# The biases' share of a rotation as two products of 32 rows, and the two chunks' results in two banks

## The diff under test

The weights `wr` get 32 columns for each chunk where they had 8 (the rest is set to zero once), so that after the turn chunk 0 stands on rows 0 to 31 of `wT` and chunk 1 on rows 32 to 63. The biases' product has 32 rows for each chunk, where it had 128 rows of which all but 8 met zeros. The two biases' products are issued one after the other, then the two products of `moT`. The result of chunk c goes to bank 1 + c, from column 272 on; both were in bank 2. Since bank 1 is also that of the logits, `logits(u)` now waits until `mix_logit(u - 2)` has read its bank, and `rotate(t)` until the logits of tile t + 1 are read. In VectorE's list of tile 1 `mix_logit(0)` moves up, ahead of `logits_out(2)`. The steps of `b2r` become two copies.

```diff
-        b2r = sb("b2r", [P, C, D1])
+        b2r = sb("b2r", [P, D1])
...
-        wr = sb("wr", [P, 2, C, E])
+        wr = sb("wr", [P, 2, C, DH])
...
+        def turned_bank(c):
+            return pa[:, 1 + c, TURNED:TURNED + D1]      # TURNED = C * (D + E)
...
-                g.tensor_tensor(wr[:, u % 2], w1st[:, :, :], w2nd[:, :, :], ALU.add).then_inc(s_w, 1)
+                link.need("wr")
+                g.tensor_tensor(wr[:, u % 2, :, 0:E], w1st[:, :, :], w2nd[:, :, :], ALU.add).then_inc(s_w, 1)
...
-                g.memset(b2r[:, :, :], 0.0).then_inc(s_empty_rows, 1)
+                g.memset(b2r[:, :], 0.0).then_inc(s_empty_rows, 1)
+                link.mark("wr", g.memset(wr[:, :, :, :], 0.0))
...
-                a.activation(wT[0:C * E, :], pa[0:C * E, 3, 0:P], ACT.Copy).then_inc(s_wT, 1)
+                a.activation(wT[0:C * DH, :], pa[0:C * DH, 3, 0:P], ACT.Copy).then_inc(s_wT, 1)
...
-                v.tensor_tensor(b2r[0:C * E, :, :], pa[0:C * E, 2, 256:256 + D1].unsqueeze(1).broadcast_to([C * E, C, D1]),
-                                b2m[0:C * E, :].unsqueeze(2).broadcast_to([C * E, C, D1]), ALU.mult).then_inc(s_rot, 1)
+                for c in range(C):
+                    ins = v.tensor_copy(b2r[DH * c:DH * c + E, :], pa[0:E, 2, 256:256 + D1])
+                ins.then_inc(s_rot, 1)
...
-                turned = pa[:, 2, 0:C * D1].rearrange("p (c n) -> p c n", c=C)
+                turned = pa[:, 1:1 + C, TURNED:TURNED + D1]
...
             expert(1, 2)
             expert(1, 3)
+            mix_logit(0)
             logits_out(2)
             first_peak(2)
...
             first_rank(2)
             first_hot(2)
-            mix_logit(0)
             centred_heads(3)
...
             def logits(u):
                 pe.wait_ge(s_xn_first, u + 1)
                 pe.wait_ge(s_sc, 2 * TILES)
                 after(pe, s_abp, u)
+                after(pe, s_diff, u - 1)
...
             def rotate(t):
                 pe.wait_ge(s_wT, t + 1)
                 pe.wait_ge(s_rot, 2)
                 after(pe, s_diff, t)
+                pe.wait_ge(s_abp, min(t + 2, TILES))
                 for c in range(C):
-                    bank = pa[:, 2, D1 * c:D1 * c + D1]
-                    m.matmul(bank, wT[:, :], b2r[:, c, :], start=True, stop=False)
-                    pe.wait_ge(s_mo, t + 1)
-                    ins = m.matmul(bank, moT[:, P * c:P * c + P], rot[:, :], start=False, stop=True)
+                    rows = slice(DH * c, DH * c + DH)
+                    m.matmul(turned_bank(c), wT[rows, :], b2r[rows, :], start=True, stop=False)
+                pe.wait_ge(s_mo, t + 1)
+                for c in range(C):
+                    ins = m.matmul(turned_bank(c), moT[:, P * c:P * c + P], rot[:, :], start=False, stop=True)
                 ins.then_inc(s_m_ps, 1)
...
-                m.matmul(last_turned(c), wT[:, :], b2r[:, c, :], start=True, stop=False)
+                rows = slice(DH * c, DH * c + DH)
+                m.matmul(last_turned(c), wT[rows, :], b2r[rows, :], start=True, stop=False)
```

More of the change, by code:

```diff
@@ L65 @@
 PLAIN = 4
+TURNED = C * (D + E)
 FIRST = [("ident", P), ("wgr", 3 * 2 * NH), ("bgate", 2 * NH)]
@@ L1763, in rotated_biases @@
                 pe.wait_ge(s_rot, 1)
-                m.matmul(pa[0:C * E, 2, 256:256 + D1], b2t[:, :], rot[:, :],
+                m.matmul(pa[0:E, 2, 256:256 + D1], b2t[:, 0:E], rot[:, :],
                          start=True, stop=True).then_inc(s_rot_ps, 1)
@@ L1790, in weights_t @@
                 pe.wait_ge(s_hc, min(t + 2, TILES))
-                m.transpose(pa[0:C * E, 3, 0:P], wr[:, t % 2].rearrange("p c e -> p (c e)"),
+                m.transpose(pa[0:C * DH, 3, 0:P], wr[:, t % 2].rearrange("p c e -> p (c e)"),
                             ident[:, :]).then_inc(s_wT_ps, 1)
```

## The program it belongs to

```
x = x + mlstm(layernorm(x), ctx, ctx)      # gated attention, 4 heads of 32
y = layernorm(x)
xn = layernorm(y) * gamma + beta
abel   = gelu(xn @ abel_w + abel_b)
logits = xn @ moe_gate_w + moe_gate_b      # top 2 of 8 experts, softmax over the two
h   = gelu(xn @ ew1[e] + eb1[e])           # 128 -> 256, all 8 experts
eo  = h @ ew2[e] + eb2[e]                  # 256 -> 128
moe = sum_e w_dense[:, e] * eo[e]
for i in range(3): moe = moe @ expm(gens[i])           # "the rotation"
gate = sigmoid(concat(abel, moe) @ gc_w + gc_b)
out  = x + y + abel * (1 - gate) + moe * gate
```

## Baseline

| | |
|---|---|
| time, median of 3 runs | 107.8 us (107.32 to 108.5) |
| the profiled execution's own time | 107.44 us |
| its span on the slowest core, of 104.1 to 105.7 us | 105.7 us |
| TensorE busy | 99.4 us (94%) |
| VectorE busy | 74.7 us (71%) |
| ScalarE busy | 56.8 us (54%) |
| TensorE busy from 61 to 100 us | 39.00 of 39.00 us, granted clock 1.00 |
| granted clock from 22 to 29 us | 0.50 in six of seven windows of 1 us, 0.58 in the first |

### Its profile

One profiled execution on the slowest core, in us unless ns is written; L12 is line 12 of the kernel. 1 busy time (PEld: TensorE's weight loads), 2 busy tenths in 40 slices (PEclk: granted clock), 3 DMA queues, 4 the chain that ended last, 5 costly groups with the idle time before them and its releaser, 6 DMA issues. The chain is left out here.

```text
span 105.7 us, 2795 instructions; the slowest of 8 cores (104.1 to 105.7 us)
## 1 busy us (share of the span) xinstructions
PE 99.4 (94%) x920; PEld 93.0 (88%) x920; DVE 74.7 (71%) x312; ACT 56.8 (54%) x158; POOL 35.5 (34%) x81
## 2 busy tenths in 40 slices
PE   6989899989999999999999999999999999999940
PEld 6988798879658999999999899999999999999930
DVE  0657994999898977779977664995665775523950
ACT  4016715757968755267456619465719548345340
POOL 1370050002000594428264494265679003400000
PEclk9999999965599999999999999999999999999997
DMA  2889999810000000000000000000100001000101
GB/s 61 188 155 245 289 280 290 352 65 0 3 0 0 0 6 0 0 0 9 0 0 6 3 0 0 0 0 0 59 0 3 0 0 53 3 0 0 49 7 50
DMA packets 2478, 5.75 MB, mean 54 GB/s; under 512 B 352, under 2 KB 1440, under 8 KB 2208
## 3 DMA queue, kind: packets, MB, share of 16 engines
q1 hardware_dynamic: 2464, 5.57, 18.7%
HBM read 5.05 MB, written 0.52 MB: 53 GB/s over the span
## 5 line engine op out<-in xcount | busy, mean ns | idle before, releaser
L751 ACT ACTIVATE hT<-pb,prm 128x256 f32<-128x256 f32 x64 | 27.6, 470 | 16.0 <-PE pb L1812 11.7
L1826 PE MATMUL pb<-w2s,hT 128*128 128x128 f32 x252 | 33.2, 275 | 0.0
L1826 PEld LDWEIGHTS pb<-w2s,hT 128*128 128x128 f32 x252 | 30.8, 191 | 0.3 <-issue 0.2
L1291 DVE SCALAR_TENSOR_TENSOR acc<-pb,wr,acc 128x128 f32<-128x128 f32 x55 | 16.7, 345 | 11.8 <-PE pb L1826 11.7
L1810 PE MATMUL pb<-xnh,w1l 128*128 128x256 f32 x56 | 18.6, 333 | 0.0
L1812 PE MATMUL pb<-xnh,w1h 128*128 128x256 f32 x56 | 15.6, 279 | 0.0
L1811 PE MATMUL pb<-xnl,w1h 128*128 128x256 f32 x56 | 15.6, 279 | 0.0
L1810 PEld LDWEIGHTS pb<-xnh,w1l 128*128 128x128 f32 x56 | 10.6, 189 | 0.2
L1811 PEld LDWEIGHTS pb<-xnl,w1h 128*128 128x128 f32 x56 | 10.6, 190 | 0.0
L1812 PEld LDWEIGHTS pb<-xnh,w1h 128*128 128x128 f32 x56 | 10.5, 187 | 0.0
L1736 PE MATMUL pb<-warm 128*128 128x128 f32 x46 | 8.7, 341 | 1.0 <-DVE warm L1342 1.0
(11 more groups left out here) (224 smaller groups left out, 219.7 us busy)
## 6 DMA issues: line engine op xcount, KB each, us to landing
w1f<-in_w SPq DMA_DIRECT2D x1, 1024.0 KB, 12.6
w2s<-in_w SPq DMA_DIRECT2D x1, 1024.0 KB, 15.1
vbd<-in_ctx_v SPq DMA_DIRECT2D x1, 792.0 KB, 14.3
xs<-in_x SPq DMA_DIRECT2D x1, 384.0 KB, 4.5
gmat<-in_gens SPq DMA_DIRECT2D x1, 384.0 KB, 6.1
cT<-in_ctx_t SPq DMA_DIRECT2D x1, 384.0 KB, 9.2
out<-res SPq DMA_DIRECT2D x3, 128.0 KB, 1.9
prm<-in_params SPq DMA_DIRECT2D x1, 287.0 KB, 13.3
```

What stands on the lines that cost most here:

```text
L751: a.activation(hT[:, e % 2, f, :], pb[:, f, 0:T], ACT.Gelu, bias=b1[:, HF * e + f:HF * e + f + 1]).then_inc(s_h, 1)
L1291: ins = v.scalar_tensor_tensor(out=acc[:, par, c, :], in0=product, scalar=weight, in1=acc[:, par, c, :], op0=ALU.mult, op1=ALU.add)
L1826: ins = m.matmul(output_bank(t, e, c), hT[:, e % 2, f, P * c:P * c + P], w2s[:, HF * e + f, :], start=(f == 0), stop=(f == HF - 1))
```

## A guess before measuring

TensorE was taken to bound the kernel from 61 to 100 us; plus 1.15 us of wait at logits(2), minus 0.45 for the rotations of tiles 1 and 2, gave plus 0.7: 108.5 us, range 107.3 to 110.2.

## On the chip

Run time went up by 2.0%.

The changed kernel takes 110.34 us, the kernel before in the same set of runs 108.14 us: a ratio of 1.020, with a 95% interval of 1.016 to 1.024. It is slower by about 2.2 us. The forecast was 108.5 us, with a range up to 110.2. One of the changed kernel's six runs took 124.5 us, with the granted clock of four of its cores between 0.81 and 0.89; such slower runs, which the other kernels have too, are left out of the ratios and of the means over runs, but not of the medians.

What follows compares the result with a forecast made beforehand.

Steps and rivals of the forecast that it cites:

- TensorE bounds this part: From 61 to 100 us TensorE is busy every microsecond at full clock, so savings or waits there move the end one for one.
- the new wait: Logits(2) waits for mix_logit(0) behind expert 3 of tile 1, then diff; TensorE goes on near 65.2 us, 1.15 us later.
- the first saving: The 0.22 us saved by the biases' pair in the rotation before logits(2); already counted in the 1.15 us.
- tile 3's logits don't wait: At logits(3), 81.18 us, no wait: diff of tile 1 starts at 80.23 and ends half a microsecond before.
- the slow branch of the forecast: The hole of over a microsecond may make TensorE's clock fall to half again, bringing 110 us or more.
- the row form as a saving of 0.67 us: In three dense-stretch rotations, 32-row products overlap, so the biases' pair costs what one does: 0.22 us less per rotation.
- the forecast of +0.7 us: Whole change: plus 1.15 us for the wait, minus 0.45 for the rotations of tiles 1 and 2, giving 108.5 us.
- the last tile's pair as hidden: In the last tile's rotation the biases' pair doesn't count, as the turns behind it wait for VectorE's last sums.
- The best case: The wait at logits(2) is mostly hidden, diff coming sooner or the stall absorbed; only savings stay, 107.2 us.

## Review

### Why the prediction was wrong

The change made the kernel slower, 110.34 against 108.14 us (ratio 1.020, 1.016 to 1.024), for two reasons that the runs set apart: TensorE waits in front of tile 2's logits, the products that now share a bank with tile 0's rotated sums, until VectorE has read that bank, and this step of VectorE stands behind an expert's sum (1.49 us, the main cause); and the biases' products of 32 rows cost more than the products of 128 rows that they replace (0.57 us). With both undone and the two banks, wider weights and copies kept, the ratio was 1.0025 (0.998 to 1.007), and the stretch from the transposition of tile 0's sums to the last result, which all eight cores run in the same time, took 47.19 us, where it was 47.20 before the change and 49.25 after.

- **Right: TensorE bounds this part.** The forecast took from it that every wait there moves the end one for one. Of the 2.2 us, 2.05 appear as added length behind 55 us. Nothing that TensorE lost in its hole was won back later.
- **Right: the new wait, a little too small.** The forecast had logits(2) wait for `mix_logit(0)` behind expert 3: 1.15 us net of the first saving, 1.37 without it. The trace shows TensorE idle for 1.26 us until `diff`, and with `mix_logit(0)` placed ahead of expert 3, in VectorE's idle time, the stretch shrank by 1.49 us. Of the 0.12 that the forecast lacked, about 0.07 is how the products start after the hole: logits(2) to the next rotation took 13.64 us with the wait and 13.57 without. Most of the rest is the way from the start of VectorE's sum to logits(2), 1.15 us (65.53 to 66.68) where the forecast had 1.08.
- **Right: tile 3's logits don't wait, and the clock didn't fall.** The profile counts one wait of TensorE for `diff`. The granted clock stayed 1.00, TensorE's full 2.4 GHz level, from 31 to 102 us, with the hole inside, so the slow branch of the forecast played no part.
- **Wrong: the row form as a saving of 0.67 us, 0.22 in each of three rotations.** This is the step that failed: the form cost 0.57 us, and that makes 1.24 of the 1.35 us by which the forecast of +0.7 us missed the 2.05. It took the overlap from the attention scores, where the 32 passes of sixteen products of 32 rows start within 0.27 us, and priced only the pair. The overlap is real: with the pair issued three times an extra pair cost 0.225 us, half of two products of 128 rows. What was left out is the change of form, twice per rotation. In the trace a product is two recorded passes, and in a row of one form passes start 0.11 us apart. Going in, the pair starts 0.20 us after the last hidden product instead of 0.11, and its own second passes start 0.21 us after the first instead of 0.11. Coming out, `moT` starts 0.20 us after the pair's last pass instead of 0.11, and its second pass 0.21 us after its first instead of 0.11. At each change the weight load starts together with its product, where it otherwise runs 0.11 us ahead. That is 0.39 us against 0.22 saved, a net loss of 0.17 per rotation: 1.17 us from hidden to outputs instead of 1.00. Three rotations make 0.51 us, and with the last tile's pair the form cost 49.25 - 48.68 = 0.57 us when it alone was undone. The Trainium skill, TensorEngine Tiling (Array Packing), section Key Properties, says that changing the tiling mode drains TensorE. The trace agrees, with about 0.2 us lost at each of the two changes as its number.
- **Wrong in a small way: the last tile's pair as hidden.** The forecast had the last tile's pair cost nothing, as the transposition behind it waits for VectorE's sum. That transposition began 0.07 us after the sum before the change (100.30 to 100.37 us) and 0.14 after it (102.29 to 102.43). Its distance from the pair's last pass is the 0.11 us of products in a row before the change and the 0.20 us of a change of form behind it, which fits the pair, and not the sum, holding it last. The rest of the form's cost, about 0.06 us, is this.
- **A small slip beside it.** The best case, with only the savings left, was put at 107.2 us; 107.8 - 0.67 is 107.1.
- **The sum.** With the wait at 1.49 and the form at plus 0.57 instead of minus 0.67 it is 2.06 us, the measured 2.05. The remaining 0.15 of the 2.2 is within what the runs can tell. The first 55 us differ from core to core by more than 1 us in each profile. The clock has a part in it: each core stood at half for 3 to 4 us or for nearly 7, two of eight for the longer time before the change and four after it, and these came to the transposition of tile 0's sums at 55.9 us in the mean in both profiles, the others at 55.0 and 55.4. That these differences come from the change was not shown, and with both causes undone the mean span of the cores was 105.65 us, where it was 105.69 before the change.

### What to carry to other kernels

Packing small products onto row groups pays when many of them stand together. For a lone pair between full-array products, add the price of two changes of form (0.39 us here) to the sum before the saving (0.22 us). By these numbers two such pairs in a row would about break even, an estimate that no run here tried. When a buffer's new home brings a wait between two engines that follow fixed lists, look at what stands ahead of the releasing step on its engine: here one place in VectorE's list, in idle time that was there anyway, was worth 1.49 us. And when whole times scatter by more than the effect, compare the length of one stretch on all cores: all cores agreed within 0.03 us here, where the ratio's interval was at least 0.4 us to either side. One kernel here had the expected 0.57 us in its stretch and not in its time.

### What the runs showed of the hardware that had not been expected

- A pair of 32-row products of 129 columns on two row groups costs 0.225 us among its like, but 0.42 us when a 128-row product follows, and the two products of 128 rows behind it need 0.54 us where they need 0.45 otherwise. The loss stands in the passes on both sides of each change of form, with the weight load no longer ahead of its product.
- TensorE's granted clock stayed at full through a hole of 1.26 us in a busy stretch. In the same profile it had stood at half for 3 to 7 us on every core between 21 and 30 us, where TensorE was recorded busy most of the time with single waits of a few tenths.
- This half-clock stretch isn't fixed: in the profile of the kernel with both causes undone three of the eight cores never went to half before 100 us. In the profiles of all four experiments cores of the first die also stood at 0.81 for about 5 us between 41 and 49 us, which the profiles before and after the change do not show. Both lie ahead of the stretch that was compared.
- Eight cores whose first 55 us differ by more than 1 us run the rest in the same time, within 0.03 us before and after the change and 0.07 in the run with three pairs.
